# A gated two-layer attention and FFN kernel: order of the loads and ScalarE work at the passage to the last layer, and the place of the even rows' tiles

## The edit

In both FFNs the turned tiles of even rows get buffers of their own, allocated right behind `xt1`, where `lands` was; only row 0 still uses `stage[2]` and `stage[3]` (`xt_first`). The landing buffers of the row transfers move to `lora_a`, and two of the three landing buffers of the context (layer 0) move to the memory of `stage[6]` and `stage[7]`. `deviation` is issued ahead of the W head of tile 3 instead of tile 0. W tiles 2 to 5 of the last layer are loaded one per attention step, over four steps, instead of two per step over two. GpSimd scales B ahead of the variances of its step, and the last load of the context also waits for `u_done`.

```diff
--- before.py
+++ after.py
@@ -1030,9 +1030,10 @@
         sem = lambda n: c.enter_context(nc.semaphore(f"f{layer}_" + n))
 
         rows_t = lambda t: t[:].rearrange("p (t n) -> p t n", n=P)
-        xt = [tuple(rows_t(env["stage"][i]) for i in (2, 3)), two("xt1", [P, NT, P])]
-        lands = sb("lands", [P, 2, N])
-        land = [lands[:, i] for i in range(2)]
+        xt_first = tuple(rows_t(env["stage"][i]) for i in (2, 3))
+        xt = [None, two("xt1", [P, NT, P])]
+        xt[0] = two("xt0", [P, NT, P])
+        land = [env["lora_a"][:, i] for i in range(2)]
         blocks = [over(nc, f"f{layer}_blocks{i}", [P, N], F32, env["stage_at"] + 16 * N + 4 * N * i) for i in range(2)]
         by_tile = lambda t: t.rearrange("p (g k i) -> p k g i", g=4, i=32)
         grouped = lambda t: t[:].rearrange("p k (g i) -> p k g i", i=32)
@@ -1052,7 +1053,7 @@
 
         known, head_at = (slice(0, NB), NT - 1) if layer == 0 else (slice(0, NB - 1), NT - 2)
         last_pair = env["last_pair"]
-        AS, c_lands = env["attention_sems"], (env["lora_a"][:, 0], env["lora_a"][:, 1], env["lora_b"][:, 1])
+        AS, c_lands = env["attention_sems"], (*(over(nc, f"f{layer}_c_land{i}", [P, N], F32, env["stage_at"] + 4 * N * (6 + i))[:] for i in range(2)), env["lora_b"][:, 1])
         block = c.enter_context(nc.Block())
 
         @block.sync
@@ -1161,7 +1162,7 @@
                     if first and j == NT - 1:
                         turn(1)
                     for n in range(2):
-                        mm = three_pass(pe, work_ps[par][:, n], pair(xt[par], slice(None), j),
+                        mm = three_pass(pe, work_ps[par][:, n], pair(xt_first if first else xt[par], slice(None), j),
                                         pair(wt, slice(None), j, slice(n * 512, n * 512 + 512)),
                                         first=j == 0, last=j == NT - 1)
                 mm.then_inc(S["mm"], 1)
@@ -1179,7 +1180,7 @@
             def head(b, par, slot=turn_ps):
 
                 act.wait_ge(S["turned"], b + 1)
-                act.activation(xt[par][0][:].rearrange("p t n -> p (t n)"), slot[:].rearrange("p a n -> p (a n)"),
+                act.activation((xt[1] if b else xt_first)[0][:].rearrange("p t n -> p (t n)"), slot[:].rearrange("p a n -> p (a n)"),
                                ACT.Copy).then_inc(S["xt_head"], 1)
 
             def landed_head(b, par):
@@ -1195,8 +1196,9 @@
             if layer == 1:
                 last_pair.square_mean(act)
                 roots(known, 1)
-                last_pair.deviation(act)
             for j in range(NT):
+                if j == 3 and layer == 1:
+                    last_pair.deviation(act)
                 if j == head_at:
                     head(0, 0, work_ps[0])
                 if j == 1 and layer == 0:
@@ -1247,8 +1249,9 @@
 
             def tail(b, par, slot=turn_ps):
                 wait(dve, S["xt_head"], b + 1)
-                dve.tensor_tensor(xt[par][1][:].rearrange("p t n -> p (t n)"), slot[:].rearrange("p a n -> p (a n)"),
-                                  f32(xt[par][0][:]).rearrange("p t n -> p (t n)"), ALU.subtract).then_inc(
+                rows = xt[1] if b else xt_first
+                dve.tensor_tensor(rows[1][:].rearrange("p t n -> p (t n)"), slot[:].rearrange("p a n -> p (a n)"),
+                                  f32(rows[0][:]).rearrange("p t n -> p (t n)"), ALU.subtract).then_inc(
                     S["xt_tail"], 1)
 
             def turn_blocks(b, par):
@@ -1431,13 +1434,13 @@
                     spread_sums(h)
                 if h == LAST - 6:
                     load_lora_factors(sp, env, 1)
-                if h == LAST - 5:
+                if h in (LAST - 6, LAST - 5):
                     sp.wait_ge(S["q_mm"], NB)
-                    load_w(sp, env, 1, (2, 3))
-                if h == LAST - 4:
+                    load_w(sp, env, 1, (2 if h == LAST - 6 else 3,))
+                if h in (LAST - 4, LAST - 3):
                     sp.wait_ge(S["sp_mm"], NB)
                     sp.wait_ge(S["k_mm"], NB)
-                    load_w(sp, env, 1, (4, 5))
+                    load_w(sp, env, 1, (4 if h == LAST - 4 else 5,))
                 if h == LAST - 2:
                     sp.wait_ge(S["s_mm"], 2 * LAST + 2)
                     load_lora_b(sp, env, 1, b_land[:])
@@ -1455,6 +1458,7 @@
                 if i == 0 and 2 <= b < NB - 1:
                     load_ctx_again(b - 1)
             sp.wait_ge(lora["S"]["b_turned"], 1)
+            sp.wait_ge(S["u_done"], NB - 1)
             sp.dma_start(ctx_last, env["ctx_dram"][NB - 1]).then_inc(S["knf_loaded"], 16)
 
         @block.gpsimd
@@ -1504,12 +1508,13 @@
                     tail_weights(b + 2)
                 if i == 3 and inside(b + 1):
                     tail_values(b + 1, 1)
+                if h == LAST - 1:
+                    lora_scale_b(pool, env, lora)
                 if h >= 1 and i != 1:
                     if i == 2:
                         variance(h - 2)
                     variance(h - 1)
                 if h == LAST - 1:
-                    lora_scale_b(pool, env, lora)
                     lora_tail_a(pool, lora)
 
         @block.tensor
```

## What the kernel has to compute

```python
def ffn0(x, W, bias, A, Bf, coeffs, scales):          # 16 adapters of rank 16
    out = einsum('bsd,od->bso', x, W) + bias
    return out + einsum('ebsr,eor,e->bso', einsum('bsd,erd->ebsr', x, A), Bf, coeffs * scales)

def xattn1(q, k, c, s, Wq, bq, Wk, bk, Ws, bs_):
    qp = Wq @ instance_norm(q) + bq
    kp = Wk @ instance_norm(k) + bk
    sp = Ws @ s + bs_
    attn = softmax(einsum('bcn,bcm->bnm', qp, kp))
    mean, mean_sq = attn-weighted sums of sp and of sp * sp
    std = sqrt(relu(mean_sq - mean * mean))
    return instance_norm(c) * std + mean

def ffn1(x, lora_A, lora_B, W, bias, lora_weights):   # 8 adapters of rank 16
    h = einsum('bsd,nrd->nbsr', x, lora_A)
    return x @ W.T + bias + einsum('nbsr,nor->bso', h, lora_B * (2 * lora_weights))

x = x + tanh(g_xattn[0]) * xattn0(layernorm(x), ctx, ctx, ...)   # linear attention, 8 heads
x = x + tanh(g_ffn[0])   * ffn0(layernorm(x), ...)
x = x + tanh(g_xattn[1]) * xattn1(layernorm(x), ctx, ctx, ctx, ...)
x = x + tanh(g_ffn[1])   * ffn1(layernorm(x), ...)
```

## Baseline

| | before |
|---|---|
| time, median of 3 runs | 1655.84 us (1655.41 to 1656.8) |
| the profiled execution's own time | 1656.3 us |
| its span in the trace | 1654.5 us |
| TensorE busy (PE) | 1595.4 us, 96% |
| VectorE busy (DVE) | 1265.7 us, 77% |
| ScalarE busy (ACT) | 1019.9 us, 62% |
| GpSimd busy (POOL) | 790.3 us, 48% |
| DMA queue of SyncE (q1) | 188.17 MB, 45.2% of 16 engines' span |
| TensorE busy from 1360 to 1420 us | 60.00 of 60 |
| TensorE busy from 1420 to 1460 us | 33.49 of 40 |
| TensorE busy from 1500 to 1600 us | 100.00 of 100 |

### Its profile

The page is one execution under the profiler, slowest core; times in us unless marked ns, Lnnn a source line. Parts: engine busy times, 40 slices in busy tenths (PEclk is TensorE's granted clock), DMA queues, the critical chain, the costliest instruction groups (busy, mean ns, idle before and its releaser), DMA issues. The chain is left out here.

```text
span 1654.5 us, 26839 instructions
## 1 busy us (share of the span) xinstructions
PE 1595.4 (96%) x10027; PEld 1422.9 (86%) x10027; DVE 1265.7 (77%) x1665; ACT 1019.9 (62%) x1615; POOL 790.3 (48%) x411
## 2 busy tenths in 40 slices
PE   6999999999999699999699999999999999989998
PEld 5889998999999687888599999999999999878887
DVE  6799989998998457776677888887887888666562
ACT  6777887788777324333667777777777777531010
POOL 1444454445444300000478888878888887700000
PEclk9999999999999899999899999999999999999999
DMA  3443435232323405331465677566766666704332
GB/s 109 127 124 90 112 113 146 71 90 76 91 65 77 127 28 146 84 98 51 105 128 135 152 155 148 142 141 141 144 147 149 149 144 163 223 14 114 101 90 75
DMA packets 146789, 189.71 MB, mean 115 GB/s; under 512 B 23408, under 2 KB 114672, under 8 KB 146672
## 3 DMA queue, kind: packets, MB, share of 16 engines
q1 hardware_dynamic: 146672, 188.17, 45.2%
HBM read 64.31 MB, written 8.45 MB: 44 GB/s over the span
## 5 line engine op out<-in xcount | busy, mean ns | idle before, releaser
L1481 POOL TENSOR_TENSOR x_pt_l<-x_pt_land,x_pt_h 128x1024 fp32r<-128x1024 f32 x128 | 304.6, 2402 | 104.0 <-ACT x_pt_h L1655 104.0
L1544 PE MATMUL acc<-x_pt_h,x_v_h 128*128 128x256 f32 x1024 | 290.9, 284 | 2.5 <-POOL x_pt_l L1481 2.5
L1544 PE MATMUL acc<-x_pt_h,x_v_l 128*128 128x256 f32 x1024 | 291.5, 285 | 0.0
L1544 PE MATMUL acc<-x_pt_l,x_v_h 128*128 128x256 f32 x1024 | 290.5, 284 | 0.0
L271 POOL TENSOR_TENSOR a_qs<-a_qs,a_qrec 128x1024 f32<-128x1024 f32 x64 | 121.9, 1905 | 289.4 <-DVE a_qrec L617 289.4
L1544 PEld LDWEIGHTS acc<-x_pt_h,x_v_h 128*128 128x128 f32 x1024 | 194.0, 189 | 5.4 <-POOL x_pt_l L1481 2.9
L1544 PEld LDWEIGHTS acc<-x_pt_l,x_v_h 128*128 128x128 f32 x1024 | 193.4, 189 | 2.6
L1544 PEld LDWEIGHTS acc<-x_pt_h,x_v_l 128*128 128x128 f32 x1024 | 193.8, 189 | 0.0
L1732 DVE TENSOR_REDUCE x_smax<-work 128x1 f32<-128x1024 f32 x128 | 155.0, 1222 | 36.0 <-PE work L41 31.4
L1655 ACT ACTIVATE x_pt_h<-x_pt_land 128x1024 fp32r<-128x1024 f32 x128 | 128.3, 1050 | 75.8 <-PE acc L1544 60.8
L1738 DVE STREAM_TRANSPOSE x_p<-x_p 128x1024 f32<-128x1024 f32 x128 | 154.7, 1232 | 7.1 <-ACT x_p L1648 1.9
(11 more groups left out here) (284 smaller groups left out, 4222.3 us busy)
## 6 DMA issues: line engine op xcount, KB each, us to landing
x_pt_land<-x_p SPq DMA_DIRECT2D x256, 256.0 KB, 5.0
a_qt<-a_qb SPq DMA_DIRECT2D x256, 128.0 KB, 2.7
f_lands<-f_blocks SPq DMA_DIRECT2D x112, 128.0 KB, 2.7
stage<-in_ctx SPq DMA_DIRECT2D x17, 512.0 KB, 4.1
X<-in_x SPq DMA_DIRECT2D x16, 512.0 KB, 4.6
w_rows<-in_L_ffn_W SPq DMA_DIRECT2D x16, 512.0 KB, 7.3
x_rcp_all<-sums SPq DMA_DIRECT2D x64, 128.0 KB, 4.1
out<-X SPq DMA_DIRECT2D x16, 512.0 KB, 2.6
```

Source lines behind the costliest of these rows:

```text
L1481: pool.tensor_tensor(pt_l[h % 3][:, t], pt_land[h % 3][:, t], f32(pt_h[h % 2][:, t]), ALU.subtract).then_inc(S["pt_tail"], 1)
L1544: mm = pe.matmul(out, w[:, k, e, :], moving(x, k), start=k == 0 and e == 0 and n == 0, stop=k == NT - 1 and e == 1 and n == 2)
```

## On the chip

New time over old: 0.9961, so close to no change.

| | before | after |
|---|---|---|
| time, median of 6 runs each, measured together | 1655.62 us (1653.96 to 1656.8) | 1649.42 us (1645.99 to 1650.39) |
| ratio to before, 95% interval | | 0.9961 (0.9948 to 0.9973) |
| span of the profiled execution | 1654.5 us | 1647.2 us |
| TensorE busy | 1595.4 us | 1590.1 us |

A forecast was written before the change was run, and what follows sets the result against it. The prediction took TensorE as the bound, through its waits at the passage and slower matmuls of even rows. 1655.8 - 3.0 (passage) - 4.2 (even rows) = 1648.6; it predicted 1648.8 us, range 1646.0 to 1653.0.

The forecast's parts named there:

- forecast gain on even rows: Both FFNs: matmuls with stationary tile in `stage` take 396 ns against 389; moving seven even rows per layer saves 4.2 us.
- PSUM bank: Rival cause of slow even rows, which also use the other bank; place given three in four; if bank, 1652.8 us.
- the place in memory: Even rows' stationary tiles: their place in `stage` causes the 0.3 us longer rows; chance three in four.
- way to a slower kernel: Side-by-side pairs slow odd rows, 4.2 us more; later W tile delays last attention transfer some 2 us; about 1659.
- Deviation behind the third W head: Passage into the last FFN: W heads on ScalarE start about 2 us sooner, counted as 2.0 us.
- 0.6 for the clock: Passage: the stretch at granted clock 0.66 behind TensorE's wait mostly vanishes, worth up to 1.7, counted as 0.6 us.
- B scaled sooner: Passage: scaling B ahead of the variances removes TensorE's 0.96 us wait; 0.4 us kept.
- the engine that closes the block: Attention block's end: VectorE's tail of B then closes it, so only 0.4 of the 0.96 us is kept.
- One W tile per step: End of the attention: one W tile per step instead of two takes nothing away, TensorE being already full there.
- 3.0 at the passage: Passage into the last FFN: 2.0 for sooner heads, 0.4 for B and 0.6 for the clock, 3.0 us together.

## Afterwards

### Why the prediction was right, and where a step of it failed

**What made the kernel faster.** The main cause is where the even rows' stationary tiles start, modulo 256 bytes, relative to the moving W tiles. Before, an even row's stationary tile started at 160 modulo 256 and W's tile, the moving operand, at 128, 32 bytes apart, and an even row took 11.19 to 11.20 us, an odd one, whose tile matched, 10.88 to 10.90. After, both start at 128 and all rows take 10.88. With the new places, but `deviation`, the W loads and the scaling of B as before, the kernel took 1652.9 us, 0.9971 of before (0.9960 to 0.9982) or 4.8 us less, where the whole change has 0.9961 (0.9948 to 0.9973) or some 6.5 us. The two intervals overlap, so the rest of the change is seen in the traces and not in the total.

**The forecast gain on even rows, 14 x 0.3 = 4.2 us, from matmuls of 396 ns in place of 389: right in size.** The first FFN's rows became 2.22 us shorter and the last FFN's 2.50, 4.7 in all. It was right that the PSUM bank was not the cause, as even rows kept theirs.

**The reason given, the place in memory, was right only in the word.** The prediction gave the tile's place three chances in four against the PSUM bank, and did not say what about the place costs. Put back into the lower memory at a start that matched W's, the tiles kept all rows at 10.88 us (1649.32 us in all). Left in the upper memory but set 32 bytes on, with W's tiles moved by 128 bytes, they made all rows 11.20 us, and the kernel took 1660.24 us, 1.0015 of before: odd rows too were slow, whose own tiles nobody had touched. With the even tiles and W's both set 32 bytes on, even rows took 10.89 and odd ones 11.19, the reverse of before. The prediction also named, as its way to a slower kernel, that pairs lying side by side might slow the odd rows; side by side at matching starts they do not. Nothing in the prediction asks for a matching start, so that the new tiles have one was luck: they stand in one chain of allocations with W's, each a whole multiple of 4096 bytes long, where the old ones stood in another buffer.

**What the starts do to a matmul.** TensorE loads weights while matmuls run: from 1500 to 1600 us after, matmuls were busy for all 100 us and weight loads for 82.84. In these traces a 512-column matmul takes 226.7 ns (10.88 us / 48) at matching starts, 229 at a distance of 64 bytes (10.99 / 48), and 233.2 (11.19 to 11.20 / 48) at the others. The Trainium skill, page "TensorE: Matmul & The Clock Gate", section "Step-by-step: what each phase is for", says that loading the next tile's weights doesn't steal SBUF read bandwidth from the running matmul. If the two reads never met, the start of the one operand against the other should not matter; here it changes the pace by some 6.5 ns or 3% of a matmul, and where a page and a measurement differ, the measurement decides. That the two reads meet in SBUF would fit, but was not shown.

**Deviation behind the third W head, forecast 2.0 us for the earlier heads and 0.6 for the clock: 2.99 measured, by errors that cancel.** The first W head starts 2.03 us sooner after the block's start, and TensorE's wait for the first W tail fell from 2.58 to 0.53 us. With the places alone, the wait was 2.58 again but the clock behind it stayed full, and the way from the block's start to the head of row 1 was 32.30 us, against 33.93 before and 30.94 after. So the order is worth 1.36 us and the low clock (0.66 from 1455 to 1460 before) another 1.63. A cleaner pair agrees: of two kernels with the W loads and the scaling of B as before, both at the full clock there, the one with the new order of `deviation` needed 30.97 us and the one with the old order 32.30. Both terms were mis-sized, 2.0 that measured 1.3 to 1.4 and 0.6 that measured 1.6, and the sum came near by luck. Nor is 2.99 steady: in four other kernels with the new order, TensorE stood 3.24 to 3.70 us at the block's start, the granted clock fell behind that (0.53 to 0.92 from 1450 to 1455), and the way was 31.53 to 33.05 us. With `deviation` alone put back in front, the way was 32.29 us and the total (0.9962 of before) could not be told from the change's.

**B scaled sooner, forecast 0.4 us of the 0.96 that TensorE waited for it: nothing in these two traces.** The stretch from the mean of step 62, of 63, to the last FFN took 7.20 us against 7.13. TensorE no longer waits for scaled B, but it must wait for VectorE at the end of the block, 2.19 us in place of 0.47. VectorE's update of X, which reads two tiles from SBUF, took 2.83 us in place of 1.69, beside GpSimd's subtractions; with the moves (the W loads one per step, and B scaled ahead of the variances) undone it took 1.38. GpSimd's subtraction for the tail of A took 2.39 us in place of 3.39, and 3.37 with the moves undone: one of the two engines is slower in each kernel, and the moves changed which. The Trainium skill, page "SBUF — State Buffer", section "Who interferes with whom", says that a VectorE instruction with two SBUF inputs contends with a GpSimd one that reads SBUF; the trace agrees, by these durations. The prediction had named VectorE as the engine that closes the block and not that it would get slower. Two kernels of the experiments without the moves took 8.29 and 8.52 us for this stretch, six with them 6.90 to 7.69, so some 1 us may be gained here, though the kernel before, without them, had 7.13. Against that, a longer stand of TensorE at the block's start went with a lower clock: 3.70 us in the kernel with the tiles low in memory, and a granted clock of 0.73 from 1445 to 1450. In the total, with the two moves undone and the rest of the change kept, the kernel took 1647.96 us, 0.9939 of before (0.9918 to 0.9961), an interval that overlaps the whole change's.

**One W tile per step, forecast to bring nothing: no gain seen.** TensorE was full from 1360 to 1420 us in both traces (60.00 of 60), and the 612 us up to the mean of step 62, in which the loads lie, were 0.31 us longer. The later W tile did not hold up the last attention transfer by the 2 us of the prediction's way to a slower kernel: VectorE waited 1.12 us for it where it had waited 2.11. No run changed the loads alone.

**The sum.** The terms (3.0 at the passage and 4.2 for the rows) forecast 7.2 us less and the point 7.0 (1648.8); measured were 1649.42 us, about 6.5 less by the ratio. Of the nearness, the rows' term is earned in its size; the passage came to 2.9 in the traces (2.99 - 0.07) by errors that cancelled. The difference from the terms' own 7.6 us in the traces (2.22 + 2.50 + 2.99 - 0.07) is of the size of what the clock does elsewhere: 1.25 us were lost at the start of the second attention on the same instructions.

### What to carry to other kernels

When equal matmuls run at two paces in a stretch where TensorE never stops, compare the starts of the two SBUF operands modulo 256 bytes before anything else; here a 32-byte difference cost 3% of every matmul, and a buffer allocated ahead of them whose size is no multiple of 256 bytes is enough to make or lose it. A padding meant for one operand moves all that is allocated behind it, so look at the row that should not have changed. And work brought forward on GpSimd can lengthen VectorE's two-input instructions beside it (2.83 us in place of 1.69 here): look at which engine closes the block.

### What the runs showed of the hardware that was not expected

- The pace of a matmul depends on the distance of the two operands' starts: 10.88 to 10.90 us for 48 matmuls at distance 0 modulo 256, 10.99 at 64, and 11.19 to 11.20 at 32, 96, 128 and 224. The height in memory does not matter (byte 91520 and byte 146048 give the same).
- The low-rank products of the last FFN run near the slow pace too: in the kernel after, starts at 1447.21, 1447.44, 1447.67, 1447.90 and 1448.13, and 232 ns from start to start over six such groups. The distance of a matmul's own two tiles doesn't explain it: it is 32 bytes in one matmul of three (tiles at 160 and 128 modulo 256) and 0 in the other two. From each moving tile to the stationary tile of the next matmul it is 32 bytes, one way or the other, every time. But these matmuls come in sixes, and the first of a series can be slow at distance 0 as well: of twelve score matmuls of the second attention in the same kernel, all of whose tiles start at 128, the first four steps took 0.93 us (1004.19 to 1005.12, 233 ns each) and the last six 1.36 (1005.35 to 1006.71, 227 ns). No run tried either.
- The same wait of 2.58 us in front of the same matmuls was followed by a granted clock of 0.66 in one kernel's trace and of 1.00 in another's.
- Which of VectorE and GpSimd is the slower at the end of the attention goes with the order of GpSimd's work: in the three kernels without the moves on the W loads and B, VectorE's update of X took 1.38 to 1.69 us and GpSimd's subtraction for the tail of A 3.36 to 3.39; in the six with them, 2.53 to 3.32 and 2.39 to 2.41.
